# Slot-to-token map of a graph and expert kernel: bf16 one-hots and a token number in two parts

## The diff under test

The one-hots, and the rows of numbers that they are compared with on VectorE, become bf16. The number of a token, up to 12500, isn't exact in bf16, so it is split: part 0 holds the token's place in its block plus one (1 to 128), part 1 the number of the block's first token (a multiple of 128), both exact. The two parts stand side by side in one buffer of 412 columns, each made by a tensor_scalar of its own, and one product covers both. At the end VectorE copies one half of the sum out of PSUM and adds the other. GpSimd and ScalarE still read f32 and now write bf16.

```diff
-        low_oh = [sb(f"low_oh{i}", [P, P]) for i in range(OH)]
-        high_oh = [sb(f"high_oh{i}", [P, SLOTS]) for i in range(OH)]
+        low_oh = [sb(f"low_oh{i}", [P, P], BF16) for i in range(OH)]
+        high_oh = [sb(f"high_oh{i}", [P, 2, SLOTS], BF16) for i in range(OH)]
+        col16, row16, slot_map = sb("col16", [P, SLOTS], BF16), sb("row16", [P, P], BF16), sb("slot_map", [P, SLOTS])
...
+            st.did(v.tensor_copy(row16[:, :], K.row[:, :]))
...
             st.did(v.tensor_copy(col[:, :], col_i[:, :]))
+            st.did(v.tensor_copy(col16[:, :], col_i[:, :]))
             st.settle()
             for k in range(2 * NB):
                 r, b = k // NB, k % NB
                 if k >= OH:
                     dve.wait_ge(mapped, k - OH + 1)
-                v.tensor_scalar(high_oh[k % OH][:, :], col[:, :], high[:, r, b:b + 1], tok[:, b:b + 1],
-                                ALU.is_equal, ALU.mult).then_inc(high_made, 1)
+                for part, token in ((0, tok[:, 0:1]), (1, float(b * P))):
+                    v.tensor_scalar(high_oh[k % OH][:, part, :], col16[:, :], high[:, r, b:b + 1], token,
+                                    ALU.is_equal, ALU.mult).then_inc(high_made, 1)
                 if k % 3 == 2:
-                    v.tensor_scalar(low_oh[k % OH][:, :], K.row[:, :], low[:, r, b:b + 1], None,
+                    v.tensor_scalar(low_oh[k % OH][:, :], row16[:, :], low[:, r, b:b + 1], None,
                                     ALU.is_equal).then_inc(low_by_dve, 1)
...
             dve.wait_ge(mapped, 2 * NB)
-            st.did(v.tensor_scalar(empty[:, :], ps_map[:, 0:SLOTS], 0.0, BEYOND, ALU.is_equal, ALU.mult))
-            st.did(v.tensor_scalar(from_i[:, :], ps_map[:, 0:SLOTS], -1.0, 0.0, ALU.add, ALU.max))
-            st.settle()
-            st.did(v.scalar_tensor_tensor(to_i[:, :], ps_map[:, 0:SLOTS], -1.0, empty[:, :], ALU.add, ALU.add))
+            st.did(v.tensor_copy(slot_map[:, :], ps_map[:, SLOTS:2 * SLOTS]))
+            st.settle()
+            st.did(v.tensor_tensor(slot_map[:, :], slot_map[:, :], ps_map[:, 0:SLOTS], ALU.add))
+            st.settle()
+            st.did(v.tensor_scalar(empty[:, :], slot_map[:, :], 0.0, BEYOND, ALU.is_equal, ALU.mult))
+            st.did(v.tensor_scalar(from_i[:, :], slot_map[:, :], -1.0, 0.0, ALU.add, ALU.max))
+            st.settle()
+            st.did(v.scalar_tensor_tensor(to_i[:, :], slot_map[:, :], -1.0, empty[:, :], ALU.add, ALU.add))
...
             for k in range(2 * NB):
                 pe.wait_ge((low_by_pool, low_by_act, low_by_dve)[k % 3], k // 3 + 1)
-                pe.wait_ge(high_made, k + 1)
-                t_.matmul(ps_map[:, 0:SLOTS], low_oh[k % OH][:, :], high_oh[k % OH][:, :],
+                pe.wait_ge(high_made, 2 * (k + 1))
+                t_.matmul(ps_map[:, 0:2 * SLOTS], low_oh[k % OH][:, :], high_oh[k % OH][:, :, :].rearrange("p a n -> p (a n)"),
                           start=(k == 0), stop=(k == 2 * NB - 1)).then_inc(mapped, 1)
```

## The program it belongs to

```python
x = x + gnn(layernorm(x), edge_attr, W, w_att_src, w_att_dst, src, dst)   # 12500 nodes x 256, 200000 edges
x = x + ffn(layernorm(x))

# ffn: 6 experts of three 256x256 layers, two experts for each token
rh = relu(features @ router_w1 + router_b1)
expert_logits = softmax(rh @ router_w2 + router_b2)
top_w, top_i = top_k(expert_logits, 2)
routing_weights = softmax(top_w)
h1 = relu(features @ expert_w1[e] + expert_b1[e])
h2 = relu(h1 @ expert_w2[e] + expert_b2[e])
expert_out = h2 @ expert_w3[e] + expert_b3[e]
combined = sum over the two chosen e of expert_out * routing weight
```

## Baseline

| | |
|---|---|
| median of 3 runs | 3243.91 us (3243.89 to 3252.16) |
| the profiled execution | 3247.97 us, span 3246.2 us |
| mean granted TensorE clock | 0.863 of full speed |
| PE busy | 2351.3 us (72%) |
| DVE busy | 1787.3 us (55%) |
| ACT busy | 1503.8 us (46%) |
| POOL busy | 2189.2 us (67%) |

### Its profile

One profiled execution on the slowest core, in us unless ns is written; L12 is line 12 of the kernel. 1 busy time (PEld: TensorE's weight loads), 2 busy tenths in 40 slices (PEclk: granted clock), 3 DMA queues, 4 the chain that ended last, 5 costly groups with the idle time before them and its releaser, 6 DMA issues. The chain is left out here.

```text
span 3246.2 us, 61769 instructions
## 1 busy us (share of the span) xinstructions
PE 2351.3 (72%) x15568; PEld 1904.9 (59%) x15569; DVE 1787.3 (55%) x3822; ACT 1503.8 (46%) x2731; POOL 2189.2 (67%) x2064
## 2 busy tenths in 40 slices
PE   2673666667667677667777777777767999898995
PEld 1552545555555555556565666666646787777774
DVE  4453444445555556667677777777769433332232
ACT  0562222333344444445555565666654554444442
POOL 0004777777777777777777777777614777777775
PEclk9996777778787777888888888899888999999997
DMA  3444555555555555566666566656524355545443
GB/s 96 146 147 134 155 156 155 157 162 164 165 165 164 166 166 168 167 175 178 173 185 181 173 187 177 182 176 186 164 78 63 62 79 81 81 78 80 80 79 47
DMA packets 232170, 452.82 MB, mean 139 GB/s; under 512 B 55832, under 2 KB 148796, under 8 KB 230783
## 3 DMA queue, kind: packets, MB, share of 16 engines
q0 software_dynamic: 114816, 265.53, 35.2%
q1 hardware_dynamic: 76924, 142.54, 13.7%
q10 hardware_dynamic: 39924, 38.86, 3.7%
HBM read 379.15 MB, written 69.01 MB: 138 GB/s over the span
## 5 line engine op out<-in xcount | busy, mean ns | idle before, releaser
L977 POOL DMA_INDIRECT m_rows<-table,src_col x1568 | 1600.1, 1020 | 729.3 <-issue 700.1
L1363 PE MATMUL m_A<-m_msg,m_by_edge 128*128 128x260 f32 x3920 | 1176.3, 463 | 259.0 <-issue 207.4
L1363 PEld LDWEIGHTS m_A<-m_msg,m_by_edge 128*128 128x128 f32 x3920 | 895.9, 235 | 451.9 <-issue 270.3
L1217 ACT ACTIVATE m_apart<-m_drow,nid 128x1024 bf16 x297 | 341.0, 1148 | 726.2 <-SPq L945 684.9
L1053 DVE TENSOR_TENSOR m_msg<-m_rows,m_A 128x2048 f32<-128x2048 f32 (+1 forms) x294 | 568.2, 1932 | 115.1 <-issue 109.3
L1349 PE MATMUL m_E<-m_look_parts,m_by_node 128*128 x7104 | 246.9, 168 | 259.4 <-ACT m_by_node L1220 258.7
L1349 PEld LDWEIGHTS m_E<-m_look_parts,m_by_node 128*128 128x128 bf16 x7104 | 232.8, 98 | 343.7 <-issue 307.4
L1571 POOL DMA_INDIRECT out<-x_con,x_to_i x206 | 329.2, 1598 | 105.0 <-issue 78.7
L1029 DVE TENSOR_TENSOR m_z<-m_E,m_rows 128x64 f32<-128x64 f32 x295 | 65.9, 224 | 566.9 <-PE m_E L1349 435.7
L1220 ACT ACTIVATE m_by_node<-m_apart,m_one 128x1024 bf16<-128x1024 bf16 x297 | 340.9, 1148 | 9.7
L1013 DVE SCALAR_TENSOR_TENSOR m_by_edge<-dst_col,m_less_base,row 128x1024 f32<-128x1024 f32 (+1 forms) x295 | 325.3, 1103 | 0.7 <-issue 0.2
(11 more groups left out here) (245 smaller groups left out, 2232.3 us busy)
## 6 DMA issues: line engine op xcount, KB each, us to landing
m_drow<-edges SPq DMA_DIRECT2D x196, 512.0 KB
m_rows<-table,src_col POOLq DMA_INDIRECT x1568
table<-f_rowbuf SPq DMA_DIRECT2D x14, 924.0 KB, 5.0
ydram<-m_y ACTq DMA_DIRECT2D x49, 264.0 KB
m_xb<-in_x ACTq DMA_DIRECT2D x48, 256.0 KB
out<-m_x ACTq DMA_DIRECT2D x48, 256.0 KB
f_xin<-in_x SPq DMA_DIRECT2D x13, 896.0 KB, 6.5
x_w<-in_L_ffn_expert_w SPq DMA_DIRECT2D x18, 256.0 KB, 5.7
```

Of the source, the lines that this page charges most:

```text
L977: nc.gpsimd.indirect_dma_start(rows[:, g % RING, j, :], None, table, bass.IndirectOffsetOnAxis(ap=K.src_col[:, g, j:j + 1], axis=0)).then_ ...
L1217: a.activation(apart[i][:, :], drow[:, bass.ds(g % RING, 1), :].rearrange("p a n -> p (a n)"), ACT.Abs, bias=K.nid[:, bass.ds(b, 1)], scal ...
L1363: m = t.matmul(psA[i][:, 0:MSG], by_edge[i][:, j, :], msg[i][:, j, :], start=(j == tiles[0]), stop=(j == tiles[-1]))
```

## Forecast, written ahead of the run

The prediction took VectorE's pace of one-hots to bound the map stretch: 196 steps at 0.487 us are 95.5 us against 75.5, plus about 1.3 us of copies and addition, +21 us, giving 3265 us, with 3250 to 3286 us 8 times in 10.

## Timing with the edit

The edit cost 0.63% of the run time.

| | before | changed |
|---|---|---|
| median | 3244.01 us (3243.89 to 3252.16) | 3267.88 us (3260.83 to 3269.95) |
| ratio | | 1.0063, 95% interval 1.0042 to 1.0085 |
| span of the profiled execution | 3246.2 us | 3259.1 us |
| first high one-hot to start of the last product | 2459.0 to 2534.8, 75.8 us | 2452.1 to 2546.9, 94.8 us |
| first high one-hot to the end of the span | 787.2 us | 807.0 us |

The kernel is slower by 0.42 to 0.85%, 14 to 28 us; the medians are 24 us apart, the ratio gives 20. The profiled execution came to the stretch 6.9 us earlier than that of before, in stages that the change doesn't touch, so its span shows only 12.9 us; from the first high one-hot on it is 19.8 us longer, and 19.0 of these lie between the first one-hot and the last product.

What follows compares the result with a forecast made beforehand.

Steps and rivals of the forecast that it cites:

- VectorE sets the pace, not TensorE: From 2459 to 2535 us VectorE has no idle time mid-stretch, while ScalarE and GpSimd wait for products; TensorE's product isn't paid for.
- The cheaper product gains almost nothing: On TensorE, two f32 passes become one bf16 pass of 412 columns, which only has to stay below VectorE's pace.
- Most of a VectorE instruction here is fixed time: In the one-hots on VectorE, some 190 ns of a high and 135 ns of a low are fixed; 206 elements are 105 ns.
- bf16 halves the time of an element and so gives little back: VectorE's one-hots: 243 and 188 ns for the two high, 168 ns for the low, 1461 ns for three steps.
- The sum: 196 steps take 95.5 us against 75.5 us now, copies and addition add about 1.3 us: +21 us.
- 1.3 us around them: Copies for row16 and col16, and copy and addition of the two parts, ahead of the stage and at its end.

## Looking back

### Why the prediction was right

The kernel became slower, by 0.63% in the ratio, 20 us of 3244 (24 between the medians, 3244.0 and 3267.9); the forecast was 21 us, to 3265. The main cause is the second VectorE instruction of each step. It was isolated with a product of only 206 columns, at the same granted TensorE clock of 0.50: with two one-hots a step the stretch from the first high one-hot to the last product was 98.8 us, with one it was 62.7 us. With the change's own product of 412 columns it fell as well, from 94.8 to 62.7 us, and the whole kernel took 0.9967 (0.9956 to 0.9978) of the time before the change; but there the clock rose too, to a mean of 0.95.

- *VectorE sets the pace, not TensorE.* Right. With two one-hots a step, halving the product's columns from 412 to 206 shortened a product from 504 to 332 ns, at the granted clock of 0.50 (1.2 GHz) in both, and the stretch got no shorter (98.8 us after 94.8).
- *The cheaper product gains almost nothing.* Right for this change, with less margin than the words suggest. In the kernel before TensorE set the pace of the first nine steps, 6.34 us of the chain; at VectorE's pace of 0.36 us a step they would take some 3 us less (an estimate). Later TensorE worked off what had piled up at 0.35 us a step, which is what a f32 product costs it at full clock:

```profile
2479.94 3.15 PEld L1831 LDWEIGHTS x_H<-x_high_oh,x_low_oh 128*128 128x128 f32 x18
```

That is two loads for each of nine steps, in 3.15 us. VectorE's pace was 0.36 to 0.38 us a step. With one bf16 one-hot it came down to 0.32 us, and there a f32 product would be the limit (not run).
- *Most of a VectorE instruction here is fixed time.* Right. It was worked out from two tensor_scalars of 196 and 320 elements (323 and 386 ns, 0.51 ns an element) and the distance between starts: 190 ns fixed for a one-hot with two column operands, 135 ns with one. In the kernel before, an added f32 tensor_scalar of 2 columns held its successor back by 0.13 us and made the stretch 105.5 us long instead of 75.8. The page "Vector Engine (DVE) Microarchitecture Reference" of the Trainium skill, section "5.2 Measured stream behaviour on trn2", has about 75 ns for an instruction; the tensor_scalars with column operands of this trace cost 130 to 190 ns, and the measurement decides.
- *bf16 halves the time of an element and so gives little back.* Right as an estimate: starts lay 0.24 us apart after a part 0, 0.18 to 0.19 after a part 1, 0.16 after a low one-hot (forecast 0.243, 0.188, 0.168), and three steps took 1.44 us (forecast 1.461). The Trainium skill's page "VectorE: DVE Perf Modes", in its tier table, gives tensor_scalar in SBUF four elements a cycle in bf16 and two in f32. The medians agree with that: 320 ns in bf16 after 377 ns in f32 for 206 columns, 57 ns less where half of 0.51 ns x 206 is 53.
- *The sum.* Forecast 95.5 us for the 196 steps and 1.3 us around them; no row was given for the 1.3. Measured 94.8 us, against 75.8; around them 0.3 us more from the slots' low parts to the first one-hot (an additional cast), and 0.8 us more from the last product to the first gather (3.3 after 2.5 us, the copy and the addition). Together 20.1 us; from the first one-hot to the end of the span it was 19.8 us. After the first gather the two profiled executions are equally long (708.9 us both).
- *What the type alone would give.* The prediction hadn't worked this out. With bf16, one one-hot a step and a product of 206 columns the stretch was 62.7 us against 75.8: 13 us gained. The whole kernel took 0.9965 (0.9955 to 0.9975) of the time before, but there the rows after the map came from a fixed list, and from the first gather on the profiled execution took 704.9 us instead of 708.9, so the stretch is the measure. The split in two parts then cost 32 us. In that run the token's number was rounded, so it is a measure of the cost and no replacement.

What the prediction didn't hold: where GpSimd's one-hot starts at the same time as one of VectorE's or up to 0.25 us ahead of it, that one is often longer. In the kernel before it was one in each group of three steps for most of the later part of the stretch, 0.05 us each time, which made those groups 1.14 us instead of 1.09:

```profile
2501.11 0.81 POOL L1557 TENSOR_SCALAR x_low_oh<-row,x_low 128x128 f32<-128x128 f32 x1 [0.33 <-PE x_H L1831]
2501.34 0.43 DVE L1702 TENSOR_SCALAR x_high_oh<-x_col,x_high,x_tok 128x206 f32<-128x206 f32 x1
...
2501.69 0.38 DVE L1702 TENSOR_SCALAR x_high_oh<-x_col,x_high,x_tok 128x206 f32<-128x206 f32 x1
```

With two one-hots and 206 columns it was worth 4 us (98.8 instead of 94.8), with one one-hot 3.7 us (62.7 where 59 were forecast), and some 8 us with the added tiny instruction. In the changed kernel the two engines' instructions fell so that VectorE's showed no such lengthening, though they started within 0.01 us of each other. That the sum came out within 1 us is luck in this part; with 4 to 8 us more it would still have been in the range. No run here isolates the lengthening: the rows show the coincidence alone. The Trainium skill's page "Trainium Architecture — The Big Picture", section "What this means for kernel authors", says that VectorE and GpSimd share a port pair as an exclusive lock. The lengthened rows fit a shared resource, but one held for a whole instruction isn't what they show: GpSimd's one-hot of 0.66 to 0.81 us runs beside several of VectorE's, and only one of these is longer, by 0.05 to 0.13 us.

### What to carry to other kernels

Where an engine sets the pace with many short instructions, count the instructions: with the 130 to 190 ns fixed and 50 to 100 ns for the elements of this kernel, a smaller type on twice the instructions loses. Get the fixed part from two rows of the same operation with different sizes, and the pace from the distance between starts, not from the mean durations, which overlap. A cheaper product gains nothing while its operands come later than it needs them, as here even at half the clock. Before two runs are compared, see whether the granted clock moved between them: the product of 412 columns at 2.4 GHz took 335 ns and that of 206 at 1.2 GHz 332 ns, so their equal stretches prove nothing of TensorE.

### What the runs showed of the hardware

- The granted TensorE clock stayed at 0.50 (1.2 GHz) through the whole stretch in three of the four bf16 kernels (two one-hots with 412 or 206 columns, one with 206) and reached 1.00 (2.4 GHz) only in the one with one one-hot and 412 columns. With f32, before the change and with the tiny instruction added, it rose to 1.00 too. In all of these TensorE had been busy for only 6.0 to 6.3 us of the 39 ahead of the stretch, at 0.50. With two one-hots a step the lower clock cost nothing: a product 172 ns shorter didn't shorten the stretch.
- A busy share near 100% of PE was no sign of a bound: 92.6 of 94.8 us in the changed kernel, and 65.9 of 98.8 with half the columns, with no gain. A bf16 product was recorded with 504 ns for 412 columns at 0.50, 332 for 206 at 0.50 and 335 for 412 at 1.00; that is the time of the columns at 1.2 or 2.4 GHz and some 160 ns more.
- A second column operand cost a VectorE tensor_scalar some 0.05 to 0.06 us: with the same shape and type the next one started 0.24 us later where both were columns and 0.18 to 0.19 where one was a constant.
- A VectorE tensor_scalar that started 0.1 us after GpSimd's took 0.50 us instead of 0.37 in f32, one that started 0.2 us after it took 0.30 instead of 0.23 in bf16, and one that started with it took 0.46 instead of 0.33 in every second group of the run with one one-hot and 206 columns.
